# Three scanned tables instead of four, and the first three tiles of a DLRM tower in another order

## The edit

Three tables are scanned instead of four, and they come into use at tiles 2, 3 and 4; the tiles take 18, 18, 16, 14, 12, 12, 12 and 12 gathers, 114 in all. For t = 0, 1, 2 (`early_step`) PE does the look-ups, layer 2 and layer 3 of tile t and the first half (k = 0, 1) of layer 1 of tile t+1 for three of its four output blocks ahead of `sums_of_others(t + 1)`. DVE does the look-up masks and the first half of z ahead of the reduction of the gathered rows in these steps, and the pieces of the scanned tables are spread over the steps anew. Layer 3 of tiles 0 to 2 is computed by two PE matmuls from h2 in place of `weigh_units` and one. The load of the second scanned table is issued behind a load of blocks. The generation of LOOK_ORDER is only written in another way.

```diff
--- before.py
+++ after.py
@@ -41,8 +41,10 @@
 
 
 
-SCANNED = GATHERED[:-5:-1]
-FIRST_TILE = [2, 2, 3, 6]
+
+SCANNED = GATHERED[:-4:-1]
+FIRST_TILE = [2, 3, 4]
+EARLY = 3
 NS = len(SCANNED)
 SCAN_ROWS = 99
 THIRDS, THIRD = 3, 33
@@ -50,7 +52,7 @@
 PIECES = 9
 PIECE_ROWS = SCAN_ROWS // PIECES
 KEY_STEP = 128
-PLAN = {0: (8, 2, 4), 1: (4, 2, 4), 2: (3, 0, 0), 3: (0, 0, 4), 4: (2, 0, 3)}
+PLAN = [(0, 7, 2, 0), (3, 2, 2, 2), (4, 3, 2, 0)]
 
 SCANS = [sum(first <= t for first in FIRST_TILE) for t in range(TILES)]
 GATHERS = [(NG - n) * TILE_CHUNKS for n in SCANS]
@@ -319,7 +319,7 @@
 
         def ps_first(t, n):
 
-            if t == 0:
+            if t <= EARLY:
                 return (ps_h1[0][:, 0:TB], ps_h1[1][:, 0:TB], ps_h2[:, 0:TB], ps_s[:, TB:2 * TB])[n]
             return ps_h1[n // 2][:, n % 2 * TB:(n % 2 + 1) * TB]
 
@@ -405,11 +405,11 @@
                          ).then_inc(keys_stored, 16)
             sp.wait_ge(tables_split, LOOKS)
             load_scanned(0)
-            load_scanned(1)
             sp.wait_ge(keys_stored, 32)
             load_keys(2)
             sp.wait_ge(onehot_built, 1)
             load_blocks(3)
+            load_scanned(1)
             for t in range(TILES):
                 if t + 3 < TILES:
                     sp.wait_ge(row_picked, LOOK_NUMBER[t + 1, False, LOOKS - 1] + 1)
@@ -511,9 +511,19 @@
             copy_sums(2, other_sums)
             copy_right(0, 1)
             act.wait_ge(bias_in, 32)
-            for t in range(TILES - 2):
+            for t in range(EARLY):
                 first_units(t, 0)
-                if t >= 1:
+                first_units(t, 1)
+                copy_sums(2 * t + 3, small_sums)
+                copy_right(t + 1, 0)
+                second_units(t, 0)
+                second_units(t, 1)
+                copy_results(t, t + 1)
+                copy_sums(2 * t + 4, other_sums)
+                copy_right(t + 1, 1)
+            for t in range(EARLY, TILES - 2):
+                first_units(t, 0)
+                if t > EARLY:
                     copy_results(t - 1, t)
                 first_units(t, 1)
                 copy_sums(2 * t + 3, small_sums)
@@ -558,7 +568,7 @@
             first_units_chunk(0, 1)
             copy_sums(2 * t + 3, other_sums, halves[1])
             copy_right_chunk(1)
-            act.wait_ge(h2_total_ready, t)
+            act.wait_ge(h2_total_ready, t - EARLY)
             second_units_chunk(0, 0)
             second_units_chunk(0, 1)
             first_units_chunk(1, 0)
@@ -677,9 +687,9 @@
 
             summed = [0]
 
-            def sum_pieces(t, place):
-
-                for _ in range(PLAN[t][place] if t in PLAN else 0):
+            def sum_pieces(count):
+
+                for _ in range(count):
                     s, k = divmod(summed[0], PIECES)
                     sum_scanned(s, k)
                     summed[0] += 1
@@ -705,7 +715,7 @@
                 dve.wait_ge(h2_ready, t * NT2 + NT2)
                 dve.tensor_scalar(h2_scaled[:, :], h2[:, 0, :], W3_sb[:, 0:1], None, ALU.mult
                                   ).then_inc(h2_scaled_ready, 1)
-                dve.wait_ge(h2_scaled_ready, t + 1)
+                dve.wait_ge(h2_scaled_ready, t + 1 - EARLY)
                 dve.scalar_tensor_tensor(h2_total[:, :], h2[:, 1, :], W3_sb[:, 1:2], h2_scaled[:, :],
                                          ALU.mult, ALU.add).then_inc(h2_total_ready, 1)
 
@@ -758,24 +768,37 @@
             pick_rows(1, 0)
             pick_rows(1, 1)
             pick_rows(1, 2)
-            for t in range(TILES - 2):
-
+
+            for t in range(EARLY):
+                onehot_at, gather_at, split_at, end_at = PLAN[t]
                 build_onehot(t + 2)
-                if t >= 1:
-                    weigh_units(t - 1)
                 if SCANS[t + 1]:
                     build_scan_onehot(t + 1)
-                sum_pieces(t, 0)
+                sum_pieces(onehot_at)
+                pick_scan_rows(t + 1)
+                pick_rows(t + 2, 0)
+                pick_rows(t + 2, 1)
+                multiply_pairs(t + 1, 0)
+                pick_rows(t + 2, 2)
+                sum_pieces(gather_at)
+                sum_gathered(t + 1, 0)
+                split_gathered(t + 1)
+                sum_pieces(split_at)
+                multiply_pairs(t + 1, 1)
+                sum_pieces(end_at)
+            for t in range(EARLY, TILES - 2):
+                build_onehot(t + 2)
+                if t > EARLY:
+                    weigh_units(t - 1)
+                build_scan_onehot(t + 1)
                 pick_scan_rows(t + 1)
                 sum_gathered(t + 1, 0)
                 split_gathered(t + 1)
-                sum_pieces(t, 1)
                 pick_rows(t + 2, 0)
                 pick_rows(t + 2, 1)
                 multiply_pairs(t + 1, 0)
                 pick_rows(t + 2, 2)
                 multiply_pairs(t + 1, 1)
-                sum_pieces(t, 2)
 
             t, b = LAST, 1
 
@@ -868,8 +891,17 @@
                                          sums_t[:, :], start=True, stop=True)
                 last.then_inc(pairs_in_psum, 1)
 
+            def third_layer_units(t):
+
+                if t >= 1:
+                    pe.wait_ge(y_copied, t)
+                for k in range(NT2):
+                    pe.wait_ge(h2_ready, t * NT2 + k + 1)
+                    last = pe.matmul(ps_y, W3_sb[:, k:k + 1], h2[:, k, :], start=(k == 0), stop=(k == NT2 - 1))
+                last.then_inc(y_in_psum, 1)
+
             def third_layer(t, ps=ps_y):
-                pe.wait_ge(h2_total_ready, t + 1)
+                pe.wait_ge(h2_total_ready, t + 1 - EARLY)
                 if t >= 1:
                     pe.wait_ge(y_copied, t)
                 pe.matmul(ps, one_of_p, h2_total[:, :], start=True, stop=True).then_inc(y_in_psum, 1)
@@ -888,8 +920,7 @@
                 wait_first_half(t)
                 for n in range(KT):
                     if n == KT - 1:
-                        if t >= 1:
-                            third_layer(t - 1)
+                        third_layer(t - 1)
                         look_up_scanned(t + 1)
                     first_layer_part(t, n, (0, 1))
                     if n == 0:
@@ -906,15 +937,47 @@
                                      start=(k == 0), stop=(k == KT - 1))
                 last.then_inc(h2_in_psum, 1)
 
+            def early_step(t):
+
+                pe.wait_ge(h1_ready, (t + 1) * KT)
+                look_up_scanned(t + 1)
+                sums_of_small(t + 1)
+                pe.wait_ge(onehot_built, t + 2)
+                look_up(t + 2, 0)
+                look_up(t + 2, 1)
+                pair_factors(t + 1, 0)
+                if t == 0:
+                    pe.wait_ge(weights_in, 32)
+                second_layer_part(t, 0)
+                look_up(t + 2, 2)
+                second_layer_part(t, 1)
+                wait_first_half(t + 1)
+                first_layer_part(t + 1, 0, (0, 1))
+                first_layer_part(t + 1, 1, (0, 1))
+                third_layer_units(t)
+
+                pe.wait_ge(y_copied, t + 1)
+                first_layer_part(t + 1, 2, (0, 1))
+                sums_of_others(t + 1)
+                pair_factors(t + 1, 1)
+                first_layer_part(t + 1, 3, (0, 1))
+                pe.wait_ge(z_ready, t * 3 + 6)
+                first_layer_part(t + 1, 0, (2, 3))
+                first_layer_part(t + 1, 1, (2, 3)).then_inc(h1_in_psum, 1)
+                first_layer_part(t + 1, 2, (2, 3))
+                first_layer_part(t + 1, 3, (2, 3)).then_inc(h1_in_psum, 1)
+
             def second_layer(t):
+                if t == EARLY:
+
+                    pe.wait_ge(h1_ready, (t + 1) * KT)
+                    look_up_scanned(t + 1)
                 sums_of_small(t + 1)
                 pe.wait_ge(onehot_built, t + 2)
                 look_up(t + 2, 0)
                 look_up(t + 2, 1)
                 pair_factors(t + 1, 0)
                 sums_of_others(t + 1)
-                if t == 0:
-                    pe.wait_ge(weights_in, 32)
                 second_layer_part(t, 0)
                 look_up(t + 2, 2)
                 pair_factors(t + 1, 1)
@@ -987,10 +1050,10 @@
             look_up(1, 2)
             first_layer_part(0, 2, (2, 3))
             first_layer_part(0, 3, (2, 3)).then_inc(h1_in_psum, 1)
-
-            pe.wait_ge(h1_ready, KT)
-            second_layer(0)
-            for t in range(1, TILES - 2):
+            for t in range(EARLY):
+                early_step(t)
+            second_layer(EARLY)
+            for t in range(EARLY + 1, TILES - 2):
                 first_layer(t)
                 second_layer(t)
```

More of the change, by code:

```diff
@@ L102 @@
 LOOK_ORDER = [(t, False, i) for t in range(2) for i in range(LOOKS)]
[L103 to L107, removed]
+for step in range(TILES - 1):
+    LOOK_ORDER += [(step + 1, True, j) for j in range(scan_banks(step + 1))]
```

(1 more changed line is left out.)

## The program it belongs to

```python
# ids: (2048, 32); 23 tables of 1000 or 1250 rows, 6 of 12500, 3 of 125000, all 64 wide
e = stack([tbl_f[ids[:, f]] for f in range(32)], axis=1)      # 2048 x 32 x 64, fp32
s = sum(e, axis=-1)                                            # 2048 x 32
z = s[:, ROW] * s[:, COL]                                      # 496 pairs of fields
h = concatenate([z, dense_ctx], axis=1)                        # 2048 x 512
h = maximum(h @ W_top1 + b_top1, 0)                            # 512 x 512
h = maximum(h @ W_top2 + b_top2, 0)                            # 512 x 256
y = h @ W_top3                                                 # 256 x 1
```

## The kernel as it stood

| what | value |
|---|---|
| median of 3 executions | 188.06 us |
| profiled execution | 187.88 us |
| its span in the trace | 186.1 us |
| PE busy | 140.8 us (76%), 906 matmuls |
| DVE busy | 123.1 us (66%) |
| POOL busy | 110.7 us (60%); 106 gathers, 1043 ns mean, and 32.0 us of issue between them |
| a gather from issue to landing | 2.4 us median |
| DVE reduction of one scanned piece (L667) | 36 of them, 878 ns mean, 30.0 us |
| DVE reduction of a tile's gathered rows (L634) | 933 ns mean of 9 |
| PE waits longest | 11.7 us for DVE gather_parts (L856), 10.2 us in 3 for sum_parts (L821), 7.3 us in 2 for scan_parts (L836) |
| granted PE clock, mean | 0.936 |

### Profiler output for the unedited kernel

How to read it: one execution, slowest core, us unless ns; L and a number is a source line. 1 busy time by engine, 2 the same in 40 slices (tenths; PEclk the granted TensorE clock), 3 DMA queues, 4 the chain that set the end, 5 groups by cost and what they waited for, 6 DMA issues and landing times.

```text
span 186.1 us, 2502 instructions
## 1 busy us (share of the span) xinstructions
PE 140.8 (76%) x906; PEld 105.7 (57%) x906; DVE 123.1 (66%) x220; ACT 57.4 (31%) x120; POOL 110.7 (60%) x110
## 2 busy tenths in 40 slices
PE   0843125996006991999749999998999899999795
PEld 0411013763004670868446787686777768779684
DVE  3799985568819799658974665699969656324000
ACT  3899402023000310042203322412431242242342
POOL 2778777878777787777877787788778300000000
PEclk9999999999755897599987999999999999999999
DMA  6999999999999999999994931780420100000000
GB/s 186 347 376 386 370 381 364 321 305 371 379 377 376 356 337 374 377 310 321 384 346 111 366 87 29 260 261 14 88 62 14 21 7 0 0 0 0 4 0 0
DMA packets 19984, 40.32 MB, mean 217 GB/s; under 512 B 4804, under 2 KB 8036, under 8 KB 19972
## 3 DMA queue, kind: packets, MB, share of 16 engines
q1 hardware_dynamic: 16256, 36.56, 57.2%
q0 software_dynamic: 3392, 3.48, 7.0%
q10 hardware_dynamic: 324, 0.13, 0.3%
HBM read 39.97 MB, written 0.18 MB: 216 GB/s over the span
## 4 chain that ended last, share of the span: by engine, by line
PE 50%; POOL 19%; DVE 16%; issue 7%; DMA 4%; ACT 3%
POOL gathered L452 19%; PE ps_h1b L879 10%; DVE scan_parts L667 8%; PE ps_h L905 8%; PE ps_h1a L879 6%; PE ps_look L836 4%; PE ps_s L905 4%; DMA gathered<-in_tbl,index 3%; DVE onehot L590 3%; PE ps_look L821 3%; PE ps_h1a L1021 2%; PE ps_left L867 2%; PE ps_s L844 2%; PE ps_right L867 1%; DMA index<-in_ids_rows 1%
## 5 line engine op out<-in xcount | busy, mean ns | idle before, releaser
L452 POOL DMA_INDIRECT gathered<-in_tbl,index x106 | 110.5, 1043 | 35.2 <-issue 32.0
L667 DVE TENSOR_REDUCE scan_parts<-rows 128x11 f32<-128x704 f32 x36 | 30.0, 878 | 1.4 <-DMA rows<-in_scan_tables 1.1
L879 PE MATMUL ps_h1b<-z,W_sb 128*128 128x256 f32 x104 | 28.6, 423 | 0.0
L608 DVE SCALAR_TENSOR_TENSOR picked<-row_all,ids_sb,ps_look 128x512 bf16<-128x512 uint8 x24 | 17.3, 745 | 13.7 <-PE ps_look L821 13.6
L879 PE MATMUL ps_h1a<-z,W_sb 128*128 128x256 f32 x104 | 24.8, 391 | 1.6 <-issue 1.5
L879 PEld LDWEIGHTS ps_h1b<-z,W_sb 128*128 128x128 f32 x104 | 22.1, 217 | 3.4
L879 PEld LDWEIGHTS ps_h1a<-z,W_sb 128*128 128x128 f32 x104 | 20.1, 195 | 5.0 <-issue 2.3
L821 PE MATMUL ps_look<-onehot,sum_parts 128*32 128x256 bf16 x192 | 9.2, 298 | 10.2 <-DVE sum_parts L585 10.2
L729 DVE TENSOR_REDUCE sum_parts<-rows 128x8 f32<-128x512 f32 (+1 forms) x23 | 15.9, 742 | 1.4 <-DMA rows<-in_small_tables 1.4
L905 PE MATMUL ps_h<-h,W_sb 128*128 128x256 f32 x56 | 15.6, 428 | 0.0
L836 PE MATMUL ps_look<-scan_onehot,scan_parts 128*99 128x256 bf16 x57 | 8.2, 293 | 8.4 <-DVE scan_parts L585 7.3
(11 more groups left out here) (110 smaller groups left out, 177.4 us busy)
## 6 DMA issues: line engine op xcount, KB each, us to landing
rows<-in_scan_tables SPq DMA_DIRECT2D x36, 352.0 KB, 13.1
block_all<-blocks_dram SPq DMA_DIRECT2D x14, 768.0 KB, 12.1
rows<-in_small_tables SPq DMA_DIRECT2D x11, 320.0 KB, 5.9
rows<-in_small_tables SPq DMA_DIRECT2D x12, 256.0 KB, 6.5
gathered<-in_tbl,index POOLq DMA_INDIRECT x106, 2.4
row_all<-row_dram SPq DMA_DIRECT2D x28, 48.0 KB
W_sb<-in_W SPq DMA_DIRECT2D x4, 256.0 KB, 13.4
keys_all<-keys_dram SPq DMA_DIRECT2D x3, 192.0 KB, 7.5
```

The costliest lines, as they stand in the source:

```text
L452: pool.indirect_dma_start(gathered[:, b, n, :], None, tables[GATHERED[f]], bass.IndirectOffsetOnAxis(index[:, t * TILE_CHUNKS + c, f:f + 1 ...
L608: dve.scalar_tensor_tensor(picked[:, b, 2 * i:2 * i + 2, :].rearrange("p q n -> p (q n)"), row_all[:, b, 2 * i:2 * i + 2, :].rearrange("p ...
L667: dve.tensor_reduce(scan_parts[:, s, first:first + PIECE_ROWS], scan_rows[s % 2][:, k * PIECE_ROWS * DIM:(k + 1) * PIECE_ROWS * DIM].rearr ...
L879: last = pe.matmul(ps_first(t, n), W1_sb[:, k, n * P:(n + 1) * P], z[:, t % 2, k, :], start=(k == 0), stop=(k == KT - 1))
```

## A guess before measuring

The prediction had TensorE's early waits filled or cut, then gathers bounding the kernel from tile 4 on. Sum: 188.06 - 6.9 (layer 2 of tile 5 earlier) - 0.5 (last two tiles) = 180.7 us; stated 181.0, range 178.3 to 185.0.

## On the chip

The edit saved 4.1% of the run time.

The changed kernel takes 180.77 us (median of 4 executions), the kernel before 188.26 us beside it: ratio 0.9593, 95% interval 0.9539 to 0.9647. The profiled execution took 180.11 us, with a span of 178.3 us against 186.1.

A forecast was written before the change was run, and what follows sets the result against it.

The forecast's parts named there:

- when the gathers of tile 4 land: Gather 78 issued by 106.6 us, 2.4 to land, about 1.5 to reduce and split: layer 2 of tile 3 near 110.7.
- when TensorE comes to that tile: At the sums of tile 4: TensorE reaches them near 108 us, against 117.5 in the kernel before.
- the pace behind it: Behind tile 4: gathers set the pace; number 102 issued by 139.7 us, layer 2 of tile 5 near 143.7, 6.9 gained.
- the worth of the table pieces: On DVE: nine pieces of 0.878 us fewer, mostly off the path, with no term in the sum.
- the source that it named first for the gain: TensorE's first wait, 11.72 us for tile 1's gathers, filled with layer 2 of tile 0 and some layer 1.
- one 7 us: At layer 2 of tile 3: start near 110.7 us against 117.77, from filled wait and fewer scanned tables at tile 2.
- The change fills the first wait: TensorE's 11.72 us idle before tile 1's sums takes layer 2 of tile 0 and 1.5 us or more of layer 1.
- The rival that the forecast named: Early tiles: look-ups wait for masks behind DVE scan pieces, half clock in new gaps, near 190 us; slower chance 0.05.
- The tail of 0.5 us: In the last two tiles: one look-up fewer gives some 0.5 us.

## Review

### Why the prediction came out near, and where it went wrong

The forecast was 181.0 us with a range of 178.3 to 185.0, and the time is 180.77. The sum held. Four of its steps did not (when the gathers of tile 4 land, when TensorE comes to that tile, the pace behind it, the worth of the table pieces), two of these errors cancelled, and the source that it named first for the gain was the smaller one.

**The main cause.** The gain comes mainly from scanning three tables and not four, and from putting them to use one tile apart; the new order of the first three tiles adds little. The forecast said that the change fills TensorE's 11.7 us wait for the gathers of tile 1, and that it also asks for fewer scanned tables at tile 2, and booked both under one 7 us. With the new table schedule alone, in the old order of work, the kernel took 181.96 us, against 188.62 for the kernel before beside it: 6.7 us, where the whole change won 7.5. The new schedule has two parts. With only the fourth table left to gathers the kernel took 185.19 us, a gain of 3.4 us with an interval of 1.4 to 3.9; its trace shows 2.3 us of it behind the sums of tile 4. There the fourth table's reductions of 0.88 us on VectorE had delayed the one-hots of the scanned look-ups and the layer 3 products of tiles 4 and 5; without them a tile takes 15.43 us on TensorE, not 16.2 to 16.6. The other part, 3.2 us, is that tile 2 needs one scanned table where it needed two, and each further table comes a tile later: 7.5 us of waits for table sums turned into 4.3 us of waits for gathers. The early order (look-ups, layers 2 and 3 and part of layer 1 ahead of the sums of gathered rows) adds 1.2 us by the medians and 1.9 us of span, and the intervals of the two ratios, 0.9539 to 0.9647 with it and 0.9596 to 0.9685 without, overlap.

**The pieces that were put at nothing.** The forecast called TensorE packed from about 95 us on, at 16.2 to 16.6 us a tile, and VectorE's nine pieces fewer "mostly off the path". That step failed. The chain that ended last ran through four of them at 121.93 us, and leaving out the fourth table with its pieces gave 1.9 us in the two tiles.

**Why filling an 11.7 us hole brought so little.** "The change fills the first wait" was right as a description: the wait fell to 2.25 us. But what ends that wait is the landing of gathers, at 55.6 us in the kernel before and 55.7 in the changed one, and it isn't the end of the path. Between the sums of tiles 1 and 2, and again of 2 and 3, TensorE has the same work in both orders, save for the form of layer 3; the order only shifts which tile it belongs to. So the work done ahead is not seen as time until the kernel turns back to the old order at tile 4, where the interval lacks layer 2 and three eighths of layer 1: from the sums of tile 3 to those of tile 4 took 11.9 us (100.03 to 111.97) against 15.4 (98.45 to 113.89) with the tables alone. In between, the early steps pay: from the sums of tile 2 to those of tile 3 took 21.2 us (78.82 to 100.03) against 18.5 (79.91 to 98.45). A step waits 0.9 us for h1, 0.5 us for the copy of layer 3's result and 0.5 us for the copied sums; the old order has other matmuls there. Over three steps that is 5.6 us, against some 6.1 us of work moved ahead (an estimate: 28 matmul records, at the 1.73 us that eight of them take in the chain). That costs and gain about balance was shown with four gathers left out of tiles 2 and 3 in each order: 177.58 us with the early order, 177.75 us without it. Why the order brings 1.2 us with all gathers and nothing without these four was not isolated.

**The rival that the forecast named** (gaps in the early steps at half clock, ending near 190 us) did not come in the change, but its mechanism is there: after the waits for tiles 1 and 2 the matmuls ran at half clock. The granted clock was 0.50, the lower of its two levels (1.2 and 2.4 GHz), from 79.0 to 85.6 us, and the 4 matmuls of layer 1 at 80.52 us took 1.92 us where such a group takes 1.03. With the tables of before the same order took 190.9 us: it waited 9.05 us for table pieces, which stood behind a 3.2 us wait for a load that the change issues earlier. In the change, with its own spacing of the tables, no wait for table pieces was left.

**The gathers at tile 4.** The forecast took the 78th gather, the last that tile 4 needs, as issued by 106.6 us, 2.4 us to land and 1.5 us to reduce and split, so layer 2 of tile 3 at 110.7. It was 112.25. The issue ended at 107.2, VectorE had the rows at 110.47, 3.3 us later in place of 2.4, and the reduction and split took the 1.5 us. This term was 1.5 us too good. The 2.4 us of the profile count from the start of an issue, and the forecast added them to its end; from the start this gather took 4.2 us. A nearer row was at hand: in the kernel before, the last gather of tile 1 started at 50.10 us and VectorE had its rows at 55.61, 5.5 us later. TensorE was expected at tile 4 near 108 us and came at 110.9, so only 1.05 us of wait was left: the early steps were slower than forecast by nearly 3 us. Leaving four gathers out of tiles 2 and 3 brought 3.2 us (177.58 us), more than this wait: the wait for tile 2 and half clock behind it went too.

**The pace behind tile 4.** The forecast let the gathers set it ("after that the gathers set the pace"), 16.5 us for 12 of them. That step failed. The chain is TensorE's alone, 15.43 us a tile; the 102nd gather, the last for tile 6, was issued from 138.87 us, landed by 141.25, and was summed some 0.4 us before TensorE asked for it at 143.01. It gave 143.12 for layer 2 of tile 5, where 143.7 was forecast: by luck the 1.5 us lost at tile 4 came back through a pace that was 1.1 us a tile faster than forecast. The tail of 0.5 us measured 0.4.

**The clock behind a wait.** In the kernel with the table schedule alone, the first block of layer 2 took 3.31 us after 11.16 us without matmuls and 3.78 us after 4.05 us, against 1.92 in the packed part; the granted clock was 0.62 from 58 to 62 us and 0.51 from 79.9 to 85. The Trainium skill, "TensorE: Matmul & The Clock Gate", Part 1, says that the array's clock is passed in full or by half according to how busy the engine has lately been. The trace agrees: the blocks behind the two waits are the slow ones.

### What to carry to other kernels

Work that is moved in front of a wait is not a gain where it stands; find the later place where the path gets shorter by it, and subtract what each new step waits inside itself. A last wait of 1 us does not bound what its cause is worth: here four gathers less brought 3.2 us, as an earlier wait and half clock behind it hung on them too. Parts of one commit must be timed apart before one is given the credit. Spread the first use of prepared data over the tiles so that its preparation does not stand ahead of a look-up; that was the cheap part here, three edited lines.

### What the runs showed of the hardware

A gather on GpSimd took 0.94 us and 0.30 us to the next, in all kernels, but 1.94 to 2.38 us in the changed kernel each of the seven times that DVE built a 6144-wide one-hot meanwhile, as its timeline shows for one:

```profile
60.13 2.38 POOL L452 DMA_INDIRECT gathered<-in_tbl,index  x1 [0.30 <-issue]
60.58 1.81 DVE L600 TENSOR_SCALAR onehot<-block_all,ids_sb 128x6144 bf16<-128x6144 bf16 x1
```

The gather ends 0.1 us after the DVE operation. The Trainium skill, "DMA: Bandwidth & Descriptors", section "SWDGE vs HWDGE vs iDMA", says that GpSimd writes its descriptors into rings in SBUF and that DVE locks it out of SBUF in its two-port mode. The trace agrees with that order of events; no run here took the one-hot away to show it.

The landing of a gather is 2.4 us in the profile's median, counted from the start of its issue. The last gathers of the tiles show a spread that goes with the load on the DMA engines. That of tile 2 started at 71.59 us and VectorE had its rows at 77.06, 5.5 us later, with the engines at a share of 1.03 meanwhile; that of tile 4 took 4.2 us at a share of 0.60; that of tile 6 took 2.4 us at 0.13. That the load is the cause was not tested. For a tile on the edge, the row of the like stage decides more than the median does.
